# First attention: probabilities of four heads turned as one flat row, values laid out to match by small transfers

## What was changed

The 308 probabilities of a group are taken as one flat row and turned in three pieces of 103 columns, beginning at 0, 103 and 205; column 205 is in two pieces, and its row of values in the third piece is zero. The copy by ScalarE is then 103 x 384. The values lie in the same order of rows, and are brought there from device memory by six transfers per batch on the sync queue, of 77, 26, 51, 52, 25 and 77 rows with four pieces of 32 bytes each. The copy by GpSimd is gone. There are three products per group in place of four. The diff, cut to its core:

```diff
@@ constants and buffers
-        v = core.sb("a0_v_by_head", [S, 4, 4, D + 8], F32)
-        ones = core.sb("a0_ones", [S, 4, 4, 8], F32)
+    ROWS = 103
+    CHUNKS = (0, ROWS, W - ROWS)
+        v = core.sb("a0_v_by_row", [ROWS, 4, 3, 4, 32], F32)
-        turnedP = core.sb("a0_turned_probs", [S, 2, 4, 512], F32)
+        turnedP = core.sb("a0_turned_probs", [ROWS, 2, 4, 3 * P], F32)
-        v_ready = core.sem("a0_v_ready")
+        v_in = [core.sem(f"a0_v_in{k}") for k in range(4)]
@@ sync
             def load(b, k, first):
                 if not first:
-                    wait(sp, v_ready, b - 3)
                     wait(sp, ctx_stat_done, b - 3)
                     wait(sp, turned, b - 3)
                 sp.dma_start(ctx[:, k, :], dram["ctx"][b]).then_inc(ctx_in[k], 16)
+            def load_values(b, k):
+                wait(sp, av_done, b - 3)
+                for i in range(4):
+                    for c, first in enumerate(CHUNKS):
+                        lo = max(S * i, first + (c == 2))
+                        hi = min(S * i + S, first + ROWS)
+                        if lo < hi:
+                            sp.dma_start(v[lo - first:hi - first, k, c, :, 8 * i:8 * i + 8],
+                                         dram["ctx"][b, lo - S * i:hi - S * i].rearrange("s (g i c) -> s g i c", g=4, i=4)[:, :, i, :]).then_inc(v_in[k], 16)
...
+            def refill(i, first):
                 sp.wait_ge(mask_ready, i)
                 load_masks(i)
                 for k in range(4):
                     load(4 * i + k, k, False)
+                    if k >= 2 or not first:
+                        load_values(4 * i + k - 2, (k + 2) % 4)
@@ gpsimd
-            def values(t, k):
-                pool.wait_ge(ctx_in[k], 4 * (t - k) + 16)
-                wait(pool, av_done, t - 3)
...
-                nc.gpsimd.tensor_tensor(diagonal.rearrange("s i (g c) -> s i g c", g=4)[:, :, :, 0:8],
-                                        ctx[:, k, :].rearrange("s (g i c) -> s i g c", g=4, i=4),
-                                        ones[:, :, :, :], ALU.mult).then_inc(v_ready, 1)
@@ scalar, keep_probs
-                nc.scalar.copy(turnedP[:, p, g, :], PT[g % 2][0:S, :]).then_inc(kept, 1)
+                nc.scalar.copy(turnedP[:, p, g, :], PT[g % 2][0:ROWS, 0:3 * P]).then_inc(kept, 1)
@@ tensor, turn_probs
-                for i in range(4):
-                    mm = pe.transpose(PT[g % 2][0:S, i * P:(i + 1) * P], probs[:, p, 4 * g + i, :], T["ident"][:, :])
+                flat = probs[:, p, 4 * g:4 * g + 4, :].rearrange("p i s -> p (i s)")
+                for c, first in enumerate(CHUNKS):
+                    mm = pe.transpose(PT[g % 2][0:ROWS, c * P:(c + 1) * P], flat[:, first:first + ROWS], T["ident"][:, :])
@@ tensor, weigh
-                    pe.wait_ge(v_ready, m + 1)
+                    pe.wait_ge(v_in[k], 24 * (m - k) + 96)
...
-                for i in range(2 * half, 2 * half + 2):
+                for c in ((0, 1), (2,))[half]:
                     for g in range(4):
-                        at = i * D + 32 * g
-                        mm = pe.matmul(AV[32 * g:32 * g + 32, 0:128], v[:, k, :, :].rearrange("s i c -> s (i c)")[:, at:at + 32],
-                                       turnedP[:, k % 2, g, i * P:(i + 1) * P], start=(i == 0), stop=(i == 3))
+                        mm = pe.matmul(AV[32 * g:32 * g + 32, 0:128], v[:, k, c, g, :],
+                                       turnedP[:, k % 2, g, c * P:(c + 1) * P], start=(c == 0), stop=(c == 2))
```

More of the change, by code:

```diff
@@ L375, in _ @@
                 load(k, k, True)
-            with sp.Fori(1, NB // 4) as i:
+            sp.wait_ge(zeroed, 1)
+            for k in range(4):
+                load_values(k, k)
+            def refill(i, first):
                 sp.wait_ge(mask_ready, i)
@@ L380, in _ @@
                     load(4 * i + k, k, False)
+                    if k >= 2 or not first:
+                        load_values(4 * i + k - 2, (k + 2) % 4)
+            refill(1, True)
+            with sp.Fori(2, NB // 4) as i:
+                refill(i, False)
+            load_values(NB - 2, 2)
+            load_values(NB - 1, 3)
         @block.gpsimd
         def _(pool):
-            nc.gpsimd.memset(v[:, :, :, :], 0.0).then_inc(zeroed, 1)
-            nc.gpsimd.memset(ones[:, :, :, :], 1.0).then_inc(zeroed, 1)
+            nc.gpsimd.memset(v[:, :, :, :, :], 0.0).then_inc(zeroed, 1)
             nc.gpsimd.memset(heads[:, :, :], 0.0).then_inc(zeroed, 1)
+            pool.wait_ge(zeroed, 2)
+            nc.gpsimd.tensor_tensor(heads[:, :, :], heads[:, :, :], T["headmask"][:, :].unsqueeze(2).to_broadcast([P, 4, S]), ALU.add).then_inc(zeroed, 1)
             pool.wait_ge(zeroed, 3)
-            nc.gpsimd.tensor_tensor(heads[:, :, :], heads[:, :, :], T["headmask"][:, :].unsqueeze(2).to_broadcast([P, 4, S]), ALU.add).then_inc(zeroed, 1)
-            pool.wait_ge(zeroed, 4)
             def by_head(t, p):
@@ L399, in by_head @@
                                         heads[:, :, :], ALU.mult).then_inc(kb_ready, 1)
-            def values(t, k):
-                pool.wait_ge(ctx_in[k], 4 * (t - k) + 16)
-                wait(pool, av_done, t - 3)
-                diagonal = v[:, k, :, :].rearrange("s i c -> s (i c)")[:, 0:4 * (D + 8)].rearrange("s (i c) -> s i c", i=4)[:, :, 0:D]
-                nc.gpsimd.tensor_tensor(diagonal.rearrange("s i (g c) -> s i g c", g=4)[:, :, :, 0:8],
-                                        ctx[:, k, :].rearrange("s (g i c) -> s i g c", g=4, i=4),
-                                        ones[:, :, :, :], ALU.mult).then_inc(v_ready, 1)
             def scale(n, half, p):
@@ L423, in step @@
                     scale(n, 1, k % 2)
-                if t is not None:
-                    values(t, (k + 1) % 4)
             by_head(0, 0)
-            values(0, 0)
             pipelined_by_four(pool, NB, 3, step)
@@ L431, in _ @@
         def _(dve):
-            dve.wait_ge(zeroed, 4)
+            dve.wait_ge(zeroed, 3)
             def normal_rows(t):
@@ L516, in _ @@
             nc.scalar.preload_act_table(ACT.Exp)
-            act.wait_ge(zeroed, 4)
+            act.wait_ge(zeroed, 3)
             def high_rows(t, p):
@@ L561, in _ @@
         def _(pe):
-            pe.wait_ge(zeroed, 4)
+            pe.wait_ge(zeroed, 3)
             def turn_rows(t, k):
```

## The program it belongs to

```python
def _L0_xattn_ref(value, key, query, mask, w_out, b_out):   # value = key = ctx (64, 77, 128)
    q = query.reshape(N, Q, 16, 8)
    k = key.reshape(N, K, 16, 8)
    v = value.reshape(N, K, 16, 8)
    energy = jnp.einsum('nqhd,nkhd->nhqk', q, k)
    energy = jnp.where(mask == 0, jnp.float32(-1e+22), energy)
    attn = jax.nn.softmax(energy / jnp.sqrt(jnp.float32(E)), axis=-1)
    out = jnp.einsum('nhqk,nkhd->nqhd', attn, v).reshape(N, Q, 128)
    return out @ w_out.T + b_out
```

## The kernel as it stood

| | before |
|---|---|
| time, median of 3 | 2595.16 us (2591.68 to 2596.08) |
| profiled execution, its time | 2593.45 us |
| profiled execution, its span | 2591.7 us |
| TensorE matmul busy | 2333.9 us (90%) |
| VectorE busy | 1768.8 us (68%) |
| ScalarE busy | 1468.4 us (57%) |
| GpSimd busy | 800.0 us (31%) |
| DMA packets, whole kernel | 54484, 29.64 MB |
| L598, transposes of probabilities, 100 to 380 us | x776, 108.4 us busy |
| L611, products with values, 100 to 380 us | 61.8 us busy |
| L535, copies of turned probabilities, 100 to 380 us | x194, 581 ns each |
| L407, values spread by GpSimd, 100 to 380 us | x49, 450 ns each |

### Its profile

The page is one execution under the profiler, slowest core; times in us unless marked ns, Lnnn a source line. Parts: engine busy times, 40 slices in busy tenths (PEclk is TensorE's granted clock), DMA queues, the critical chain, the costliest instruction groups (busy, mean ns, idle before and its releaser), DMA issues. The chain is left out here.

```text
span 2591.7 us, 65241 instructions
## 1 busy us (share of the span) xinstructions
PE 2333.9 (90%) x20661; PEld 1964.1 (76%) x20661; DVE 1768.8 (68%) x4260; ACT 1468.4 (57%) x4173; POOL 800.0 (31%) x907
## 2 busy tenths in 40 slices
PE   1899998689997999999999999999999999988807
PEld 1677776657776888888888888888888888865407
DVE  4888887777776666666666666666666666567896
ACT  1566666322222666666666666666666666545965
POOL 0777776500000323333333333333333233250000
PEclk9999999589998999999999999999999999989958
DMA  5000000000000000000000000000000000000004
GB/s 138 19 14 15 12 14 7 0 1 0 0 0 3 6 5 5 5 5 4 4 5 5 5 5 5 5 5 5 4 4 5 5 5 4 5 0 0 0 0 130
DMA packets 54484, 29.64 MB, mean 11 GB/s; under 512 B 12529, under 2 KB 51954, under 8 KB 54434
## 3 DMA queue, kind: packets, MB, share of 16 engines
q1 hardware_dynamic: 49024, 25.02, 3.5%
q10 hardware_dynamic: 5410, 4.00, 0.7%
HBM read 20.61 MB, written 8.39 MB: 11 GB/s over the span
## 5 line engine op out<-in xcount | busy, mean ns | idle before, releaser
L1119 POOL TENSOR_TENSOR a_probs<-a_probs,a_rden 128x410 f32<-128x410 f32 x512 | 445.2, 870 | 991.4 <-DVE a_rden L1141 991.4
L1223 ACT ACTIVATE a_probs<-bank,a_negmax 128x205 f32<-128x205 f32 x1024 | 434.1, 431 | 430.5 <-DVE a_negmax L1135 429.2
L1176 DVE TENSOR_TENSOR a_g_lo<-bank,a_g_hi 128x512 fp32r<-128x512 f32 x256 | 177.1, 692 | 307.8 <-ACT a_g_hi L1251 246.3
L1135 DVE TENSOR_REDUCE a_negmax<-bank 128x2 f32<-128x410 f32 x512 | 297.1, 580 | 61.6 <-PE bank L50 60.4
L48 PE MATMUL bank<-a_kv_hi,a_g_hi 128*128 128x206 f32 x1024 | 303.5, 296 | 5.5 <-DVE a_g_lo L1176 2.4
L1307 PE MATMUL bank<-ident,a_probs 128*128 128x128 f32 (+1 forms) x2048 | 307.6, 272 | 0.0
L1339 PE MATMUL bank<-a_kv,wq_wk 128*128 128x128 f32 x2048 | 298.0, 289 | 0.8 <-DVE a_kv L1164 0.8
L1339 PEld LDWEIGHTS bank<-a_kv,wq_wk 128*128 128x128 f32 x2048 | 249.4, 192 | 44.3 <-issue 43.2
L50 PE MATMUL bank<-a_kv_hi,a_g_lo 128*128 128x206 f32 x1024 | 282.2, 276 | 0.0
L49 PE MATMUL bank<-a_kv_lo,a_g_hi 128*128 128x206 f32 x1024 | 282.0, 275 | 0.0
L1320 PE MATMUL bank<-a_turned_probs,a_v 128*64 128x128 f32 (+1 forms) x4096 | 281.4, 278 | 0.0
(11 more groups left out here) (294 smaller groups left out, 5039.1 us busy)
## 6 DMA issues: line engine op xcount, KB each, us to landing
a_ctx<-in_ctx SPq DMA_DIRECT2D x128, 38.5 KB
x_parked<-x SPq DMA_DIRECT2D x64, 64.0 KB, 1.6
x<-x_parked SPq DMA_DIRECT2D x16, 256.0 KB, 2.9
out_x<-x SPq DMA_DIRECT2D x16, 256.0 KB, 2.4
a_mask<-in_mask SPq DMA_DIRECT2D x16, 154.0 KB, 2.5
gate_up_raw<-in_gate_up ACTq DMA_DIRECT2D x1, 768.0 KB
blockstart<-in_blockstart ACTq DMA_DIRECT2D x1, 512.0 KB
wq_by_dim<-in_wq ACTq DMA_DIRECT2D x1, 512.0 KB
```

The costliest lines, as they stand in the source:

```text
L1119: nc.gpsimd.tensor_tensor(probs[:, s % 4, :, :], probs[:, s % 4, :, :], rden[:, 2 * s:2 * s + 2].unsqueeze(2).to_broadcast([P, 2, J]), ALU ...
L1135: nc.vector.tensor_reduce(negmax[:, 2 * s:2 * s + 2], SCORES[s % 2][:, :].rearrange("p (h j) -> p h j", h=2)[:, :, 0:J], AX.X, ALU.max, ne ...
L1176: nc.vector.tensor_tensor(g_lo[:, 512 * c:512 * c + 512], GB[:, :], g_hi[:, 512 * c:512 * c + 512].bitcast(F32), ALU.subtract).then_inc(g_ ...
L1223: e = nc.scalar.activation(probs[:, s % 4, i, :], SCORES[s % 2][:, 256 * i:256 * i + J], ACT.Exp, bias=negmax[:, h:h + 1], accum_out=den[: ...
```

## On the chip

Change in run time: +2.1%.

| | before | after |
|---|---|---|
| time, median | 2594.8 us (4 runs) | 2648.72 us (2644.62 to 2650.95, 4 runs) |
| ratio | | 1.0208, 95% interval 1.019 to 1.0225: slower, by 1.9 to 2.3% |
| span of the profiled execution | 2591.7 us | 2642.8 us |
| first to last copy of `oT` in the first attention (63 steps) | 87.1 to 448.4 us, 5.74 us a step | 83.5 to 499.9 us, 6.61 us a step |

What follows compares the result with a forecast made beforehand. TensorE was taken to bound the first attention, VectorE close behind, transfers hidden; 0.66 us less TensorE work was put at 0.45 us a batch, 64 x 0.45 = 29 us off 2594.8, giving 2566 us, range 2545 to 2680.

Steps and rivals of the forecast that it cites:

- TensorE sets the pace: First attention: TensorE, 270.3 of 280 us busy, bounds; four transposes (0.44 us) and four value products (0.22) go per batch, 0.66 us.
- A batch of 5.3 to 5.4 us: First attention: each batch gets 0.45 us shorter, 64 x 0.45 = 29 us in all.
- VectorE's floor: First attention: VectorE, untouched by the change, can't go under 5.1 us per batch plus its waits.
- Six transfers are issued four batches ahead: New value transfers of the first attention, 1,232 pieces of 32 bytes per batch: latency hidden, only throughput counts.
- The busiest DMA engine carries 170 pieces of 17 ns: Value transfers of the first attention: the busiest DMA engine needs 2.9 us per batch at the mask's packet rate, hidden.
- The way to a slower kernel: Rival in the first attention: 170 pieces at 46 ns, 7.8 us per batch, bound the stage, about 2,725 us; slower, chance 0.29.
- The range, 2545 to 2680 us: Whole kernel: range around the forecast of 2566 us; faster with chance 0.63, within 0.2% 0.08, slower 0.29.

## Review

### Why the prediction was wrong

The forecast was 2566 us, faster than before; measured were 2648.72 us against 2594.8. The main cause of the loss is the time that the sync engine needs to issue the six new transfers of a batch: 0.84 us each, 0.98 with the work between, 5.9 us for six and 7.0 us with the context load and its share of the mask load, where the arithmetic alone needs 5.35. The queue runs in order, so the context loads behind them came late and TensorE stood for 44.2 us of 280 ahead of `turn_rows`, which turns the rows and the context of the next batch. With the same pieces but two of the six transfers issued from ScalarE's queue the kernel took 2567.75 us, with all on the sync queue 2648.72.

- *TensorE sets the pace, and 0.66 us of it goes per batch.* Right. The trace shows 0.22 us less for the first two groups of transposes, 0.11 for each later one, and 0.21 for the value products: 0.65 us.
- *A batch of 5.3 to 5.4 us, 29 us for 64 batches.* Right in the result for the arithmetic alone: with the values brought in only for the first four batches the kernel took 2565.78 us against 2594.64, 5.35 us a step. The way there was less sound. The 0.45 us a batch were counted from a batch of 5.8 us, but the mean step before was 5.74, so 0.39 us of the 0.65 came off a step, 24 us over 63 steps; another 3.6 us came from an earlier first copy, which the sum did not have. VectorE's floor was also taken too high, from one batch of 5.88 us: 242.4 of 280 us at 5.74 us a step are 4.97 us, not 5.1.
- *Six transfers are issued four batches ahead, so latency is hidden and only throughput counts.* This is the step that failed, and it failed in whose throughput was counted. The prediction added up the pieces of the busiest DMA engine and put the time of the engine that issues at nothing. The profile before had the price of a plain issue in view, 0.30 us for a context load and 0.40 for a mask. Even 0.40 x 6 would have left room; the new transfers cost twice that, and the first attention before had no transfer of that form to read it from. A queue that needs 7.0 us for a batch of 5.35 falls behind in every step, however early each transfer stands in the list: by the fifteenth batch the lead was gone, and the issue of a context load began only 1.7 to 2.0 us before TensorE took the load up, after standing for it. Behind a full queue, not only the new transfers are late but every old one that shares it.
- *The busiest DMA engine carries 170 pieces of 17 ns, 2.9 us a batch: hidden.* Hidden it was. A burst showed 94 packets in 0.1 us, 12 ns each if 11 engines share them, and with the rows cut so that 224 of 1,232 pieces a batch were left the kernel still took 2642.61 us.
- *The way to a slower kernel: pieces at 46 ns, 2,725 us.* The direction of this rival came true by another mechanism. At 46 ns each the engines would have been the limit and fewer pieces would have helped.
- *The range, 2545 to 2680 us,* held the measured 2648.72 by luck: its upper part stood for slow pieces on the DMA engines, and the reason that came true was not among those named. The forecast of a faster kernel was wrong.

What an issue costs went by its pattern here, not by its bytes or rows. With one piece of 32 bytes per row in place of four, over the same rows, it fell from 0.84 to 0.30 us and the kernel took 2561.45 us; with four pieces per row but only 3 to 13 rows it stayed at 0.82 us, though such a batch has fewer pieces (224 against 308). The mask load has a third dimension on the memory side alone and takes 0.40 us; its rows lie together in the buffer. Whether the third dimension is dear only when both sides have it, or only with a number of rows that isn't a multiple of 16, no run here tells apart.

The Trainium skill, page "DMA: Bandwidth & Descriptors", section "Issuing engines are not separate DMA queues", says that DMAs started from several engines end up on the same 16 DMA engines, and that this saves only the time to initiate them, "which is usually small relative to the DMA itself". The profile of the kernel with two of six on ScalarE's queue agrees with the first half: it counts both queues' packets on the 16 engines (12.6% and 6.5% of their time). With the second half the runs disagree, and the measurement decides: six issues took 5.9 us of each batch, and taking two of the six off the sync queue was worth 81 us.

### What to carry to other kernels

Before work is moved from a computing engine to DMA, add up the issuing queue's time per step as for any other engine: number of transfers times the issue's duration in the trace, by the form of its pattern, plus the loads that already stand in that queue. If the sum is over the step, no earlier issue helps; issue part of them from an engine that has gaps, or shape the transfers so that each has two dimensions. When all computing engines become less busy at once and the wait is put down to a transfer that nobody changed, look at what stands ahead of it in its queue.

### What the runs showed that was not expected

- An issue of a transfer with four pieces per row took 0.74 to 0.93 us, one of two dimensions 0.25 to 0.34 us (one piece per row, and the context loads); the mask load lies between, at 0.40 us. The number of rows (3 to 77) hardly mattered (0.82 against 0.84 us in the median).
- The lower clock of TensorE cost the slower kernel nothing: four batches took 27.84 us with a granted clock of 0.88 and with one of 1.00, as the issuing queue set the pace.
- An issue on ScalarE's queue did not keep its copies from running: an issue of 0.85 us from 204.72 us and a copy of 0.49 us from 204.89 us overlap.
- With TensorE relieved, VectorE is nearly the limit (257.4 of 280 us), and a small part of this is not work. `normal_rows`, a VectorE operation without change, took 346 ns in the mean before and 476 ns in the kernel with the arithmetic alone; some of them take 0.89 us. The timeline there:

```profile
203.26 0.89 DVE L440 TENSOR_SCALAR a_xn<-x,x_mean,x_rstd 128x128 f32 x1
203.29 0.78 POOL L411 TENSOR_TENSOR a_k_by_head_hi<-a_k_hi,a_heads 128x308 fp32r<-128x308 f32 x1 [0.78 <-ACT a_k_hi L525]
```

  The long one lies beside a GpSimd operation of the keys that starts within 0.03 us of it; where it started 0.3 us before GpSimd's, it took 0.34 us (197.60 and 197.90 us). The Trainium skill, page "SBUF — State Buffer", section "SBUF: two separate sides", says that VectorE and GpSimd share a pair of ports, and that GpSimd or an operation of VectorE that uses this pair holds it for the whole instruction while the other blocks. The trace fits in part: the long operation ends at 204.15 us, just behind GpSimd's at 204.07, but by the record it was VectorE's that began first, by 0.03 us. No run here tests it.
